# Broadcast loads of B and C in a state-space stage: ten transfers a pair of states, or two over 128 partitions with permuted channels

## The chip, the cores and the metric

The kernel runs on one core of one Trainium2 chip. The metric is the device time of one execution in microseconds. A core has a matrix engine (TensorE, PE in the rows), VectorE (DVE), ScalarE (ACT), GpSimd (POOL) and SyncE (SP), and 16 DMA engines that all queues share. The engines run their own instruction streams and meet only at semaphores.

## The reference

The model is a small macaron of six layers over an input of 4 x 512 x 256 in float32: a routed feed-forward layer, attention, the same feed-forward layer again, a second routed feed-forward layer, a state-space layer (SSM), and the second feed-forward layer again. The change touches only the state-space layer:

```python
zxbc = hidden_states @ in_proj_w.T          # z 512, x 128, Bmat 128, C 512 columns
Bh = jnp.repeat(Bmat.reshape(b, l, HXB, N), REP, axis=2)   # 8 groups -> 32 heads
Ch = C.reshape(b, l, H, N)                                 # 32 heads x 16 states
def step(h, inp):
    xt, dtt, Bt, Ct = inp
    dA = jnp.exp(dtt[..., None] * A)
    h = h * dA + (dtt * xt)[..., None] * Bt[:, :, None, :]
    yt = jnp.einsum('bhpn,bhn->bhp', h, Ct)
    return (h, yt)
y = (y + D * xact) * jax.nn.silu(z)
return y @ out_proj_w.T
```

There are 512 channels (32 heads of 16), each with 16 states. All 16 channels of a head share that head's row of C, and the 64 channels of four neighbouring heads share a row of B.

## The kernel before

Channels lie on the 128 partitions and time (512 steps) on the free axis. The SSM stage is unrolled over 16 units J: 4 batches b times 4 tiles j of 128 channels. A unit has 8 pairs p, each of two states, so there are 128 pairs q = 8 J + p. One pair goes through this pipeline:

- SP, `load_pair`: copies the pair's two rows of B and of C from DRAM into `bb` and `cb`, every row repeated over the partitions that use it. Each partition receives 1024 floats, 4 KB. In tile j, B needs two different sources (partitions 0 to 63 and 64 to 127), C needs eight (16 partitions each). The slots are rings of three (`BSLOTS`).
- ACT, line 1062: `exp(dt * a)` for the two states, into PSUM (ring of two).
- DVE, `times_b` (line 1317): `bx = dtx * bb`. Then `scan` (line 1326): the recurrence over time into `hst` (ring of two). DVE runs `times_b(q+1)` before `scan(q)`.
- POOL, line 572: `hc = hst * cb` (ring of two).
- PE, `total` (line 844): adds the two halves of `hc` into the bank of y with two float32 matmuls.

Once a unit come further steps. PE's projections for the next unit (`job_slots` gives the pair in which each is done); ACT's softplus, convolution activation and gate; POOL's three small steps of the softplus; DVE's `times_x` (line 1307, in pair 7) and `gate_y` (line 1334, in pair 1); and once a batch the output and the next normalisation.

SP's stream is in program order and sets the order of all transfers. For unit J it is `turn_taps(J+1)` (line 412, four small copies of the convolution's input), then the eight `load_pair`s, with `store_c(J+1)` (line 421) after pair 5 and, once a batch, `store_b` after pair 4. In `load_pair` the B loads of pair q wait until `times_b(q-3)` is done (`bx_done`), and the C loads until POOL has finished pair q-3 (`hc_done`). A wait stops all that stands behind it on SP.

`laid_out` arranges the weights on the host: row order of z, x, B and C in `w_in`, parameters by channel, the taps' matrices `convd` and `skipd`, `w_dt`, `w_out`.

Of the kernel before, what the change touches and what calls it, by code (L numbers as in the profile page):

```python
# [5 lines left out]
P = 128  # L6
# [14 lines left out]
BSLOTS = 3  # L21
# [9 lines left out]
def macaron_kernel(nc, a, out):  # L31
    P_, KT, NBATCH, SEQ = a["x"].shape
# [5 lines left out]
    HD = a["wv"].shape[2]  # L38
    HEADS = C // HD
    SCALE = float(HD) ** -0.5  # L40
    HPT = P // HD
# [9 lines left out]
    DI, NST, TAPS = a["w_dt"].shape[1], 16, 4  # L51
# [12 lines left out]
    with ExitStack() as ctx:  # L64
# [21 lines left out]
        w_dt = sb("w_dt", [P, DI])  # L86
        w_out = sb("w_out", [P, JT, C])
# [12 lines left out]
        params = sb("params", [P, NPAR])  # L100
# [26 lines left out]
        b_rows = nc.dram_tensor("b_rows", (NBATCH, P, SEQ), F32, kind="Internal").ap()  # L127
        c_rows = nc.dram_tensor("c_rows", (NBATCH * JT, P, SEQ), F32, kind="Internal").ap()
# [208 lines left out]
        def _(sp):  # L337
# [58 lines left out]
            def ssm():  # L396

                sp.wait_ge(logits_ready, (ROUTED[F1A] + 1) * NBATCH)
                sp.wait_ge(xn_lo, (ROUTED[F1A] + 1) * NBATCH)
                sp.dma_start(convd, a["convd"]).then_inc(ssm_loaded, 16)  # L400
                sp.dma_start(skipd, a["skipd"]).then_inc(ssm_loaded, 16)

                def turn_taps(N):

                    b, j = divmod(N, JT)
                    sp.wait_ge(proj_taken, NTH["x", b])
                    if N >= RING:
                        sp.wait_ge(proj_ready, NTH["conv", N - RING])
                    sp.sem_inc(past_sp, 1)
                    for k in range(TAPS):  # L410
                        late = TAPS - 1 - k
                        sp.dma_start(xtap[GROUP * k:GROUP * (k + 1), N % RING, late:SEQ],
                                     xrow[GROUP * j:GROUP * (j + 1), b % RING, 0:SEQ - late]).then_inc(xtap_in[N % RING], 16)

                def store_b(b):
                    sp.wait_ge(proj_taken, NTH["B", b])
                    sp.dma_start(b_rows[b], brow).then_inc(b_stored, 16)

                def store_c(N):
                    sp.wait_ge(proj_taken, NTH["C", N])  # L420
                    sp.dma_start(c_rows[N], crow).then_inc(c_stored, 16)

                def load_pair(J, p):
                    b, j = divmod(J, JT)
                    q, r = PAIRED * J + p, (PAIRED * J + p) % BSLOTS
                    if p == 0:
                        sp.wait_ge(c_stored, 16 * (J + 1))
                        if j == 0:
                            sp.wait_ge(b_stored, 16 * (b + 1))
                    if q >= BSLOTS:  # L430
                        sp.wait_ge(bx_done, q - BSLOTS + 1)
                    sp.sem_inc(past_sp, 1)
                    for h in range(2):
                        row = (2 * j + h) * NST + 2 * p
                        src = b_rows[b, row:row + 2, :].rearrange("n s -> (n s)").unsqueeze(0)
                        sp.dma_start(bb[64 * h:64 * h + 64, r, :, :].rearrange("p n s -> p (n s)"),
                                     src.broadcast_to([64, 2 * SEQ])).then_inc(bb_in[r], 16)
                    if q >= BSLOTS:
                        sp.wait_ge(hc_done, q - BSLOTS + 1)
                    sp.sem_inc(past_sp, 1)  # L440
                    for h in range(HPT):
                        row = h * NST + 2 * p
                        src = c_rows[J, row:row + 2, :].rearrange("n s -> (n s)").unsqueeze(0)
                        sp.dma_start(cb[HD * h:HD * (h + 1), r, :, :].rearrange("p n s -> p (n s)"),
                                     src.broadcast_to([HD, 2 * SEQ])).then_inc(cb_in[r], 16)

                store_b(0)
                turn_taps(0)
                store_c(0)
                for J in range(JB):  # L450
                    if J + 1 < JB:
                        turn_taps(J + 1)
                    for p in range(PAIRED):
                        load_pair(J, p)
                        at = job_slots(J)
                        if p == 4 and J % JT == JT - 1 and J + 1 < JB:
                            store_b(J // JT + 1)
                        if p == 5 and J + 1 < JB:
                            store_c(J + 1)
# [29 lines left out]
        def _(pool):  # L489
# [49 lines left out]
            def ssm():  # L539

                def lose(N):

                    pool.wait_ge(dt_sub, N + 1)
                    pool.tensor_tensor(sp_e, sp_1, sp_e, ALU.subtract).then_inc(dt_lost, 1)

                def log_part(N):
                    pool.wait_ge(dt_lost, N + 1)
                    pool.tensor_tensor(sp_l, sp_l, sp_e, ALU.subtract).then_inc(dt_sum, 1)

                def positive_part(N):  # L550
                    pool.wait_ge(dt_sum, N + 1)
                    pool.tensor_tensor(dt[:, N % RING, :], dt[:, N % RING, :], sp_l, ALU.add).then_inc(dt_done, 1)

                def scale(b):
                    pool.wait_ge(rstd_ready, SSM_R + b + 1)
                    for k in range(KT):
                        v = xnb[:, b % RING, k, :]
                        pool.tensor_tensor(v, v, sq[:, 0, 0, :], ALU.mult).then_inc(xn_ready, 1)

                scale(0)  # L560
                lose(0)
                log_part(0)
                positive_part(0)
                for J in range(JB):
                    b, j = divmod(J, JT)
                    for p in range(PAIRED):
                        q = PAIRED * J + p
                        pool.wait_ge(scanned, q + 1)
                        pool.wait_ge(cb_in[q % BSLOTS], 16 * HPT * (q // BSLOTS + 1))
                        if q >= RING:  # L570
                            pool.wait_ge(summed, q - RING + 1)
                        pool.tensor_tensor(hc[:, q % RING, :, :], hst[:, q % RING, :, :], cb[:, q % BSLOTS, :, :],  # L572
                                           ALU.mult).then_inc(hc_done, 1)
                        if J + 1 < JB:
                            if p == 2:
                                lose(J + 1)
                            if p == 3:
                                log_part(J + 1)
                            if p == 4:
                                positive_part(J + 1)  # L580
                        if p == 7 and j == 1 and b + 1 < NBATCH:
                            scale(b + 1)
# [511 lines left out]
        def _(dve):  # L1094
# [192 lines left out]
            def ssm():  # L1287
# [21 lines left out]
                def times_b(q):  # L1309

                    r = q % BSLOTS
                    if q % PAIRED == 0:
                        dve.wait_ge(dtx_done, q // PAIRED + 1)
                    dve.wait_ge(bb_in[r], 32 * (q // BSLOTS + 1))
                    if q >= BSLOTS:
                        dve.wait_ge(scanned, q - BSLOTS + 1)
                    dve.tensor_tensor(bx[:, r, :, :], ps[:, DTX_BANK, :].unsqueeze(1).broadcast_to([P, 2, SEQ]), bb[:, r, :, :],  # L1317
                                      ALU.mult).then_inc(bx_done, 1)
# [55 lines left out]
def laid_out(v):  # L1374
# [3 lines left out]
    def two(w):  # L1378
        return np.ascontiguousarray(w.reshape(-1, P, w.shape[-1]).transpose(1, 0, 2))

    def record(gate, up, down):
# [22 lines left out]
    di, nst = v["L1_attn_A_log"].shape  # L1404
    dxb = (w.shape[0] - 2 * di) // 2
    z, xw, bw, cw = np.split(w, [di, di + dxb, di + 2 * dxb])
    jt = di // P
    cols = lambda m: m.reshape(jt, P, -1).transpose(1, 0, 2).reshape(P, -1)
    params = [cols(v["L1_attn_conv_b"]), cols(v["L1_attn_dt_proj_b"]), cols(v["L1_attn_A_log"]),
              np.tile(v["L0_ffn_gate_bias"], (P, 1))]  # L1410
    conv_w = v["L1_attn_conv_w"]
    taps, span = conv_w.shape[1], P // conv_w.shape[1]
    ch = np.arange(di)
    source = ch // (nst * (di // dxb)) * nst + ch % nst
    convd, skipd = (np.zeros((P, di), conv_w.dtype) for _ in range(2))
    for k in range(taps):
        convd[k * span + source % span, ch] = conv_w[:, k]
    skipd[ch % P, ch] = v["L1_attn_D"]
    wk = v["L0_attn_Wk"]
    return {  # L1420
        "x": np.ascontiguousarray(x.reshape(nb, seq, c // P, P).transpose(3, 2, 0, 1)),
# [6 lines left out]
        "w_in": two(np.concatenate([z, xw, bw, cw]).T),  # L1428
        "convd": convd.reshape(P, jt, P), "skipd": skipd.reshape(P, jt, P),
        "w_dtin": two(v["L1_attn_dt_in_proj_w"].T),  # L1430
        "w_dt": np.ascontiguousarray(v["L1_attn_dt_proj_w"].T),
        "w_out": two(v["L1_attn_out_proj_w"].T),
    }


# [15 lines left out]
```

## Time and profile before

| what | us |
|---|---|
| median of 3 runs | 3088.69 (3087.63 to 3093.06) |
| profiled execution, its own time | 3093.87 |
| span of the core in it | 3091.8 |
| SSM stage, first B load issued to last C load issued | 1742.5 to about 2456 |

In the page of the profile, the span is cut into 40 slices of 77.3 us with the busy share of each engine in tenths. The SSM stage fills slices 23 to 31. The granted clock (PEclk) is the TensorE clock in tenths of full speed. "DMA share" is the time that packets took on the core's 16 DMA engines as a share of the stretch, so 1.00 is sixteen packets under way all the time. It can pass 1.00 where packets overlap. "SPq" marks DMA issues on SP's queue; their duration is the time the issuing instruction occupied SP, not the transfer. The landing time runs from the issue to the semaphore.

### The profile page before, as it was taken

Reading aid. Unit: us, or ns where it says so; the run is one execution under the profiler, and the core shown is the slowest. Engines: PE = TensorE matmul, PEld = TensorE weight load, DVE = VectorE, ACT = ScalarE, POOL = GpSimd, SP = SyncE. Lnnn points to the kernel's source line nnn. Section 1 sums busy time; section 2 is a strip of 40 time slices with the busy share of each in tenths; the row PEclk is TensorE's granted clock in tenths of the full one; section 3 lists DMA queues with packets and bytes.
Section 4 is the critical chain, followed back from the end, with each engine's and each line's share of the span. In section 5 each row is a group of like instructions: output and inputs, shape, how many; then the busy total and the mean of one; then the engine's idle time right before and its main releaser. Section 6 shows DMA issues by size and latency. Waiting matters only on the chain. (4 is left out here: it accounts for less than half of the span.)

```text
span 3091.8 us, 34366 instructions
## 1 busy us (share of the span) xinstructions
PE 2684.7 (87%) x10992; PEld 1905.7 (62%) x10992; DVE 1568.4 (51%) x2331; ACT 1196.2 (39%) x2122; POOL 866.1 (28%) x588
## 2 busy tenths in 40 slices
PE   7989899999898979998999566666676689998998
PEld 5867477778586858886888222222222268876887
DVE  3444456556444444444444366666666544444444
ACT  3333333334333333333333454554544233333333
POOL 1313000000031313331333255554554413331332
PEclk8989899999898989998999788888887789998999
DMA  4323000000132423342434499898998824333333
GB/s 137 107 72 95 1 1 0 0 0 0 43 113 66 113 58 113 108 117 64 115 111 114 104 201 202 201 201 199 199 202 197 159 75 116 110 96 87 112 114 100
DMA packets 120730, 326.32 MB, mean 106 GB/s; under 512 B 31712, under 2 KB 33632, under 8 KB 120496
## 3 DMA queue, kind: packets, MB, share of 16 engines
q1 hardware_dynamic: 120624, 325.21, 42.6%
q14 instruction: 76, 0.62, 0.1%
q8 instruction: 30, 0.49, 0.1%
HBM read 312.35 MB, written 8.55 MB: 104 GB/s over the span
## 5 line engine op out<-in xcount | busy, mean ns | idle before, releaser
L612 PE MATMUL ps<-xnh,wslot 128*128 128x512 f32 x3008 | 1020.7, 401 | 49.4 <-ACT arena L905 49.4
L527 POOL TENSOR_TENSOR arena<-arena 128x512 f32<-128x512 f32 x376 | 484.1, 1288 | 1562.3 <-issue 565.6
L612 PEld LDWEIGHTS ps<-xnh,wslot 128*128 128x128 f32 x3008 | 583.8, 194 | 179.7 <-ACT arena L905 31.2
L1214 DVE TENSOR_TENSOR iwl<-arena,iwh 128x512 fp32r<-128x512 f32 x376 | 260.3, 692 | 824.1 <-ACT iwh L910 824.1
L910 ACT ACTIVATE iwh<-arena 128x512 fp32r<-128x512 f32 x376 | 237.6, 632 | 1015.6 <-POOL arena L527 1000.7
L612 PE MATMUL ps<-xnl,wslot 128*128 128x512 f32 x1504 | 601.2, 400 | 0.0
L673 PE MATMUL ps<-iwh,wslot 128*128 128x512 f32 x1504 | 534.3, 397 | 12.9 <-DVE iwl L1214 12.5
L844 PE MATMUL ps<-arena,ident 128*128 128x512 f32 x512 | 316.3, 752 | 205.5 <-POOL arena L572 205.1
L572 POOL TENSOR_TENSOR arena<-arena 128x1024 f32<-128x1024 f32 x128 | 305.7, 2389 | 353.2 <-DVE arena L1326 334.7
L844 PEld LDWEIGHTS ps<-arena,ident 128*128 128x128 f32 x512 | 108.7, 229 | 400.7 <-POOL arena L572 301.8
L673 PEld LDWEIGHTS ps<-iwh,wslot 128*128 128x128 f32 x1504 | 283.8, 189 | 101.0 <-DVE iwl L1214 36.9
L612 PEld LDWEIGHTS ps<-xnl,wslot 128*128 128x128 f32 x1504 | 292.5, 194 | 61.2
L1209 DVE TENSOR_TENSOR arena<-arena,ps 128x512 f32<-128x512 f32 x376 | 257.0, 684 | 102.1 <-PE ps L612 64.8
L1062 ACT ACTIVATE ps<-arena,params 128x511 f32<-128x511 f32 x256 | 166.1, 681 | 365.4 <-DVE arena L1326 365.3
L673 PE MATMUL ps<-iwl,wslot 128*128 128x512 f32 x752 | 294.7, 392 | 0.0
L1326 DVE TENSOR_TENSOR_SCAN arena<-ps,arena 128x1024 f32<-128x1024 f32 x128 | 291.6, 2279 | 0.0
L1317 DVE TENSOR_TENSOR arena<-ps,arena 128x1024 f32<-128x1024 f32 x128 | 156.7, 1224 | 255.5 <-DMA arena<-b_rows 203.5
L968 ACT ACTIVATE arena<-ps,nb 128x128 f32<-128x128 f32 (+3 forms) x256 | 133.3, 524 | 222.4 <-DVE nb L1267 222.3
L905 ACT ACTIVATE arena<-ps 128x512 f32<-128x512 f32 x376 | 218.4, 581 | 1.5 <-PE ps L612 1.4
L747 PE MATMUL ps<-arena 128*128 128x384 f32 (+3 forms) x512 | 192.3, 479 | 3.6 <-ACT arena L968 1.6
L1202 DVE TENSOR_TENSOR wslot<-wraw,wslot 128x768 fp32r<-128x768 f32 x188 | 180.1, 958 | 18.4 <-ACT wslot L917 10.2
L917 ACT ACTIVATE wslot<-wraw 128x768 fp32r<-128x768 f32 x188 | 156.2, 831 | 7.3 <-DMA wraw<-in_rec 7.1
(147 smaller groups left out, 2341.9 us busy)
## 6 DMA issues: line engine op xcount, KB each, us to landing
arena<-route_t SPq DMA_DIRECT2D x328, 256.0 KB, 3.9
wraw<-in_rec SPq DMA_DIRECT2D x188, 384.0 KB, 3.5
arena<-b_rows SPq DMA_DIRECT2D x256, 256.0 KB, 4.4
arena<-c_rows SPq DMA_DIRECT2D x1024, 64.0 KB, 3.6
c_rows<-sq SPq DMA_DIRECT2D x16, 256.0 KB, 3.3
arena<-route_t SPq DMA_DIRECT2D x8, 448.0 KB, 3.7
arena<-route_t SPq DMA_DIRECT2D x8, 384.0 KB, 3.4
arena<-route_t SPq DMA_DIRECT2D x8, 320.0 KB, 5.4
```

Of the source, the lines that this page charges most:

```text
L527: pool.tensor_tensor(iw[:, c, :], prod[:, c, :], wbc[:, r, c, :], ALU.mult).then_inc(weighted, 1)
L572: pool.tensor_tensor(hc[:, q % RING, :, :], hst[:, q % RING, :, :], cb[:, q % BSLOTS, :, :], ALU.mult).then_inc(hc_done, 1)
L612: last = pe.matmul(bank, w, v, start=start and n == 0, stop=stop and n == len(pairs) - 1)
L673: last = pe.matmul(ps[:, 2 * c + k, :], w, v, start=start and n == 0, stop=stop and n == 2, skip_group_check=True)
L747: pe.matmul(ps[:, 4 + u % RING, at * P:(at + n) * P], qT[:, h // HPT, i * P:i * P + P], kpad[:, h % HPT, 0:n * P], start=True, stop=False)
L844: last = pe.matmul(ps[:, Y_BANK, :], ident[:], hc[:, q % RING, i, :], start=False, stop=p == PAIRED - 1 and i == 1, skip_group_check=True)
L905: act.activation(gact[:, c, :], ps[:, 4 + c, :], ACT.Silu).then_inc(silu_done, 1)
L910: act.activation(iwh[:, c, :], iw[:, c, :], ACT.Copy).then_inc(hid_hi, 1)
L1202: dve.tensor_tensor(wslot[:, g % WSLOTS, 1, :], wraw[:, g % RAWS, :], wslot[:, g % WSLOTS, 0, :], ALU.subtract).then_inc(w_lo, 1)
L1209: dve.tensor_tensor(prod[:, c, :], gact[:, c, :], ps[:, 6 + c, :], ALU.mult).then_inc(prod_done, 1)
L1214: dve.tensor_tensor(iwl[:, c, :], iw[:, c, :], iwh[:, c, :], ALU.subtract).then_inc(hid_lo, 1)
L1326: dve.tensor_tensor_scan(hst[:, s, :, :].rearrange("p n s -> p (n s)"), ps[:, 2 * s:2 * s + 2, :].rearrange("p n s -> p (n s)"), bx[:, q % ...
```

## The change

The channels of a tile are laid on the partitions in another order: partition i * 8 + h holds channel i of head h (before, h * 16 + i). The eight heads are also taken such that the group of B is h mod 2. So a walk over the partitions cycles through the eight rows of C, and alternates between the two rows of B. Either can then be written as one transfer whose source pattern is a repeat count, then the 8 (or 2) rows, then 1024 floats. The waits on `cb_in` and `bb_in` count one transfer in place of eight or two. The rest is done on the host. The rows of z and C, the parameters, `convd`, `skipd`, `w_dt` and `w_out` are put in the new order, and no compute instruction of the chip is added, removed or resized. The bytes loaded are the same.

```diff
-                    for h in range(2):
-                        row = (2 * j + h) * NST + 2 * p
-                        src = b_rows[b, row:row + 2, :].rearrange("n s -> (n s)").unsqueeze(0)
-                        sp.dma_start(bb[64 * h:64 * h + 64, r, :, :].rearrange("p n s -> p (n s)"),
-                                     src.broadcast_to([64, 2 * SEQ])).then_inc(bb_in[r], 16)
+                    src = b_rows[b].rearrange("(g n) s -> g n s", n=NST)[2 * j:2 * j + 2, 2 * p:2 * p + 2, :]
+                    src = src.rearrange("g n s -> g (n s)").unsqueeze(0).broadcast_to([P // 2, 2, 2 * SEQ])
+                    sp.dma_start(bb[:, r, :, :].rearrange("p n s -> p (n s)"), src).then_inc(bb_in[r], 16)
                     if q >= BSLOTS:
                         sp.wait_ge(hc_done, q - BSLOTS + 1)
                     sp.sem_inc(past_sp, 1)
-                    for h in range(HPT):
-                        row = h * NST + 2 * p
-                        src = c_rows[J, row:row + 2, :].rearrange("n s -> (n s)").unsqueeze(0)
-                        sp.dma_start(cb[HD * h:HD * (h + 1), r, :, :].rearrange("p n s -> p (n s)"),
-                                     src.broadcast_to([HD, 2 * SEQ])).then_inc(cb_in[r], 16)
+                    src = c_rows[J].rearrange("(h n) s -> h n s", n=NST)[:, 2 * p:2 * p + 2, :]
+                    src = src.rearrange("h n s -> h (n s)").unsqueeze(0).broadcast_to([P // HPT, HPT, 2 * SEQ])
+                    sp.dma_start(cb[:, r, :, :].rearrange("p n s -> p (n s)"), src).then_inc(cb_in[r], 16)
...
-                        pool.wait_ge(cb_in[q % BSLOTS], 16 * HPT * (q // BSLOTS + 1))
+                        pool.wait_ge(cb_in[q % BSLOTS], 16 * (q // BSLOTS + 1))
...
-                    dve.wait_ge(bb_in[r], 32 * (q // BSLOTS + 1))
+                    dve.wait_ge(bb_in[r], 16 * (q // BSLOTS + 1))
...
-    jt = di // P
+    jt, heads = di // P, P // nst
+    by_tile = np.arange(di).reshape(jt, 2, heads // 2, nst)
+    chan = by_tile.transpose(0, 3, 2, 1).reshape(-1)
+    z, cw = z[chan], cw[by_tile.transpose(0, 2, 1, 3).reshape(-1)]
```

On SP, at the end of unit 0 and the start of unit 1, the order of issues before is this (`arena<-b_rows` is a load of B into `bb`, `arena<-c_rows` one of C into `cb`, `arena<-arena` the taps; the sizes are partitions x elements):

```order
L444 DMA arena<-c_rows 16x1024 x7
L412 DMA arena<-arena 32x509 [waits proj_taken,proj_ready]
L412 DMA arena<-arena 32x510
L412 DMA arena<-arena 32x511
L412 DMA arena<-arena 32x512
L436 DMA arena<-b_rows 64x1024 [waits c_stored,bx_done]
L436 DMA arena<-b_rows 64x1024
L444 DMA arena<-c_rows 16x1024 [waits hc_done]
L444 DMA arena<-c_rows 16x1024 x7
```

With the change the same place reads:

```order
L441 DMA arena<-c_rows 128x1x1024 [waits hc_done]
L412 DMA arena<-arena 32x509 [waits proj_taken,proj_ready]
L412 DMA arena<-arena 32x510
L412 DMA arena<-arena 32x511
L412 DMA arena<-arena 32x512
L435 DMA arena<-b_rows 128x1x1024 [waits c_stored,bx_done]
L441 DMA arena<-c_rows 128x1x1024 [waits hc_done]
```

Only the B and C loads differ; their waits stand where they stood, and the taps still come between two units. Further on in unit 1, around the store of C of the next unit, before:

```order
L436 DMA arena<-b_rows 64x1024 [waits bx_done]
L436 DMA arena<-b_rows 64x1024
L444 DMA arena<-c_rows 16x1024 [waits hc_done]
L444 DMA arena<-c_rows 16x1024 x7
L421 DMA c_rows<-sq 128x512 [waits proj_taken]
```

and with the change:

```order
L435 DMA arena<-b_rows 128x1x1024 [waits bx_done]
L441 DMA arena<-c_rows 128x1x1024 [waits hc_done]
L421 DMA c_rows<-sq 128x512 [waits proj_taken]
L435 DMA arena<-b_rows 128x1x1024 [waits bx_done]
L441 DMA arena<-c_rows 128x1x1024 [waits hc_done]
```

One load of B, a wait for POOL, one load of C: that is now all that SP does for a pair. The orders of PE, DVE, ACT and POOL are the same in both kernels.

## Rows read from the trace of the kernel before

**Rows 1.** The page: busy us, DMA share and rate in 40 slices.

```profile
PE 2684.7 (87%) x10992; PEld 1905.7 (62%) x10992; DVE 1568.4 (51%) x2331; ACT 1196.2 (39%) x2122; POOL 866.1 (28%) x588
...
DMA  4323000000132423342434499898998824333333
GB/s 137 107 72 95 1 1 0 0 0 0 43 113 66 113 58 113 108 117 64 115 111 114 104 201 202 201 201 199 199 202 197 159 75 116 110 96 87 112 114 100
```

**Rows 2.** Busy time in stretches: stretch, us, engines, PEclk, DMA share, GB/s.

```profile
1742.50:2458.00 715.50, 470.93 (x820) 174.48 (x819) 459.44 (x298) 344.98 (x476) 364.20 (x178) 0.84 0.94 200
0.00:1742.50 1742.50, 1615.70 (x7659) 1257.05 (x7660) 828.78 (x1589) 630.31 (x1282) 327.22 (x277) 0.94 0.25 69
```

**Rows 3.** Timeline of SP's queue: start us, us, what (SSM stage).

```profile
1742.48 1.15 SPq L436 DMA_DIRECT2D arena<-b_rows  x2
1743.73 3.76 SPq L444 DMA_DIRECT2D arena<-c_rows  x8
...
1784.63 2.45 SPq L412 DMA_DIRECT2D arena<-arena  x4
...
2016.13 1.09 SPq L436 DMA_DIRECT2D arena<-b_rows  x2
2017.34 3.76 SPq L444 DMA_DIRECT2D arena<-c_rows  x8
2021.21 1.09 SPq L436 DMA_DIRECT2D arena<-b_rows  x2
```

**Rows 4.** Waits in the SSM stage: waiter, releaser, us, times, longest.

```profile
SPq L440 <- POOL arena L572: 10.1, 18, 1.7
...
DVE arena L1317 <- DMA arena<-b_rows: 203.5, 113, 4.0
...
PE ps L835 <- DVE arena L1334: 22.0, 12, 3.6
...
POOL arena L572 <- PE ps L844: 18.3, 7, 4.1
```

**Rows 5.** Groups of instructions in the SSM stage: busy us, mean ns, idle before.

```profile
L844 PE MATMUL ps<-arena,ident 128*128 128x512 f32 x502 | 310.0, 751 | 202.5 <-POOL arena L572 202.0
L572 POOL TENSOR_TENSOR arena<-arena 128x1024 f32<-128x1024 f32 x126 | 301.1, 2389 | 350.5 <-DVE arena L1326 332.0 <-PE ps L844 18.3
L1326 DVE TENSOR_TENSOR_SCAN arena<-ps,arena 128x1024 f32<-128x1024 f32 x127 | 289.4, 2279 | 0.0
L1317 DVE TENSOR_TENSOR arena<-ps,arena 128x1024 f32<-128x1024 f32 x128 | 156.7, 1224 | 255.5 <-DMA arena<-b_rows 203.5 <-issue 52.0
...
L1334 DVE TENSOR_TENSOR arena<-ps,arena 128x512 f32<-128x512 f32 x15 | 10.2, 680 | 0.0
```

**Rows 6.** DMA issues by tile: duration ns min/median/max, landing us, then KB and landing.

```profile
L436 SPq DMA_DIRECT2D arena<-b_rows x256: 450/590/848, 1742.5 to 2451.5; - x128
...
DMA to landing us min/median/max: 3.4/4.4/6.2
...
L421 SPq DMA_DIRECT2D c_rows<-sq x16: 333/421/1291, 1739.5 to 2402.2; - x16
...
L359 SPq DMA_DIRECT2D wraw<-in_rec x188: 327/334/1452, 3.5 to 3051.6; - x188
...
wraw<-in_rec SPq DMA_DIRECT2D x188, 384.0 KB, 3.5
...
arena<-route_t SPq DMA_DIRECT2D x8, 448.0 KB, 3.7
```

**Rows 7.** Short stretches: stretch, us, DVE busy, PEclk, DMA share, GB/s.

```profile
13.00:15.00 2.00, 1.42 (x3) 1.00 1.10 441
...
1744.00:1746.00 2.00, 0.00 (x0) 0.50 1.00 277
...
1758.00:1759.00 1.00, 0.81 (x1) 0.50 1.09 176
```

**Rows 8.** Timeline of PE: the matmuls of one pair, four records.

```profile
1758.70 3.78 PE L844 MATMUL ps<-arena,ident 128*128 128x512 f32 x4 [12.16 <-POOL arena L572]
...
1791.01 1.88 PE L844 MATMUL ps<-arena,ident 128*128 128x512 f32 x4
```

More of the change, by code:

```diff
@@ L1406, in laid_out @@
     z, xw, bw, cw = np.split(w, [di, di + dxb, di + 2 * dxb])
-    jt = di // P
+    jt, heads = di // P, P // nst
+    by_tile = np.arange(di).reshape(jt, 2, heads // 2, nst)
+    chan = by_tile.transpose(0, 3, 2, 1).reshape(-1)
+    z, cw = z[chan], cw[by_tile.transpose(0, 2, 1, 3).reshape(-1)]
     cols = lambda m: m.reshape(jt, P, -1).transpose(1, 0, 2).reshape(P, -1)
-    params = [cols(v["L1_attn_conv_b"]), cols(v["L1_attn_dt_proj_b"]), cols(v["L1_attn_A_log"]),
+    params = [cols(v["L1_attn_conv_b"][chan]), cols(v["L1_attn_dt_proj_b"][chan]), cols(v["L1_attn_A_log"][chan]),
               np.tile(v["L0_ffn_gate_bias"], (P, 1))]
@@ L1412, in laid_out @@
     taps, span = conv_w.shape[1], P // conv_w.shape[1]
-    ch = np.arange(di)
-    source = ch // (nst * (di // dxb)) * nst + ch % nst
+    col = np.arange(di)
+    source = chan // (nst * (di // dxb)) * nst + chan % nst
     convd, skipd = (np.zeros((P, di), conv_w.dtype) for _ in range(2))
     for k in range(taps):
-        convd[k * span + source % span, ch] = conv_w[:, k]
-    skipd[ch % P, ch] = v["L1_attn_D"]
+        convd[k * span + source % span, col] = conv_w[chan, k]
+    skipd[col % P, col] = v["L1_attn_D"][chan]
     wk = v["L0_attn_Wk"]
@@ L1430, in laid_out @@
         "w_dtin": two(v["L1_attn_dt_in_proj_w"].T),
-        "w_dt": np.ascontiguousarray(v["L1_attn_dt_proj_w"].T),
-        "w_out": two(v["L1_attn_out_proj_w"].T),
+        "w_dt": np.ascontiguousarray(v["L1_attn_dt_proj_w"][chan].T),
+        "w_out": two(v["L1_attn_out_proj_w"].T[chan]),
     }
```

## The prediction, made before the changed kernel ran

> **What bounds the kernel now.** I read the page first. Outside the SSM stage PE is busy nearly all the time: 1615.7 of the first 1742.5 us [rows 2]. The loads that change are not issued there. In the nine slices of the SSM stage the picture turns: the DMA share goes to 0.8 or 0.9 and the rate stands at about 200 GB/s [rows 1], while none of the four compute engines is full. Over the 715.5 us of the stage PE is busy 471, DVE 459, POOL 364 and ACT 345 us, at a granted clock of 0.84 [rows 2]. So it is fed too slowly, and the waits say by what: DVE's `times_b` waits 203.5 us in 113 waits for the load of B [rows 4]. PE waits 202 us for POOL's product, and POOL 332 us for DVE's scan [rows 5], so both hang on DVE, and DVE on B.
>
> Why is B late? SP's queue shows it. A pair takes 1.09 us for two B issues and 3.76 us for eight C issues, and the next pair's B starts 5.08 us after this one's (from 2016.13 to 2021.21) [rows 3]. SP has nothing between them, and in the whole stage it waits only 10.1 us for POOL [rows 4]. 128 pairs of 5.08 us are 650 us. The taps (2.45 us [rows 3], about 2.6 with the gap) and the store of C (0.42 [rows 6], 0.5 with the gap) make another 50 us over 16 units. That is 700 of 715.5 us: SP issues without rest.
>
> Is SP slow by itself, or held back by full DMA queues? The very first pair answers. At 1742.48 only a few small copies have been issued, and the ten issues already take 1.15 and 3.76 us [rows 3], as in the middle of the stage. So about 0.5 us an issue is SP's own price. But the DMA engines are close behind: the rate is 277 GB/s just after the first B loads went out and 176 GB/s where C loads dominate, at a share of 1.00 and more in both [rows 7]. At the start of the kernel, where whole 128-partition loads run, the same engines move 441 GB/s at 1.10 [rows 7]. Packets of the narrow loads take longer. Both limits stand within a few per cent of each other, and the edit has to lift both to gain.
>
> **Part 1, fewer issues.** SP goes from ten issues a pair to two. The new form is not in the trace. From below: a 128-partition load of distinct rows takes 0.33 us and a store 0.42 [rows 6]. From above: twice a 64-partition B issue, 1.18 us [rows 6]. I take 0.6, nearest to the B issue, a repeated row like the new one. A pair then costs SP 1.2 to 1.4 us, in place of 5.08. SP stops being the limit.
>
> **Part 2, the shape of the transfers.** The bytes stay: 128 partitions x 4 KB x 2 is 1.05 MB a pair. At 441 GB/s that is 2.4 us, at 277 it is 3.8, at today's 200 it is 5.2. I expect the upper rates, because a wide load has been seen at 441 and a broadcast row over 112 partitions (448 KB) lands in 3.7 us, hardly later than 384 KB of distinct rows in 3.5 [rows 6]. So repeating a source row costs little; writing few partitions is what is slow.
> The Trainium skill, "SBUF — State Buffer", section "Door 1: The DMA port swizzle", puts a number on it: 16 partitions reach four of sixteen DMA ports (104 GB/s measured there), 64 partitions eight (196), 128 all (328 at 1 MiB). By that page the new pair would take about 3.2 us of DMA, an estimate, inside my two bounds; no run here has shown it yet.
>
> **Part 3, what is late next.** With SP free, the ring of three slots binds. The C load of pair q waits for POOL on pair q-3, and B of pair q+1 stands behind it on SP. Follow the loop from the end of POOL's product q-3: SP wakes (0.1 us, my allowance), issues C(q) (0.6), issues B(q+1), which lands; then `times_b(q+1)` 1.22, `scan(q)` 2.28, and POOL's product q 2.39 [rows 5]. For B's landing I start from 3.7 us for 448 KB [rows 6]. 64 KB more at 441 GB/s is 0.15, the longer issue 0.27, and C's 512 KB just ahead in the same queues is up to 0.6: between 3.9 and 4.7, and I take 4.5. The loop is 0.1 + 0.6 + 4.5 + 1.22 + 2.28 + 2.39 = 11.1 us for three pairs, 3.70 us a pair. DVE alone needs 1.22 + 2.28 = 3.50 us a pair, so DVE is just hidden behind the loop, or just is the bound.
> Per unit of eight pairs: 8 x 3.70 = 29.6. The taps stand between C of pair 7 and B of the next unit, and the ring has no slack left to hide them: 2.6. The store of C: 0.5. `gate_y` on DVE lies between `times_b` and `scan`: 0.68. POOL waits for PE's sum 18.3 us over 16 units today [rows 4]; with less slack I keep all of it, 1.1. `times_x` (pair 7) falls into the wait for the late B and costs nothing; if B were early it would cost 0.7. The host's new order costs nothing: the four compute engines have the same instructions in the same order. Sum: 34.5 us a unit, 552 us for 16. The stage is 715.5 today, so it loses 163 us.
>
> **The result.** From the profiled execution's 3093.9 us that gives 2931; from the median of 3088.7, 5 us lower, 2926. I forecast 2926.
>
> **Rival A, the DMA engines stay the limit (no change).** Their share is 0.94 of the stage [rows 2]. If 200 GB/s were set by reading the same rows over and over, and not by the narrow destinations, 1.05 MB would still take 5.24 us: 8 x 5.24 is 41.9, with 0.5 MB of taps and stores 44.5 a unit, 712 us, thus 3085. For it: the share near 1. Against it: the 448 KB broadcast, and 277 GB/s in this very stage.
> The Trainium skill, "DMA: Bandwidth & Descriptors", section "Issuing engines are not separate DMA queues", speaks for this rival: time on the issuing sequencer is usually small relative to the DMA itself, so saving it would be worth little. The trace disagrees for these transfers of 64 and 256 KB, with SP issuing 4.85 of every 5.08 us.
>
> **Rival B, slower.** In the new loads neighbouring partitions read different rows, 32 KB apart, eight of them in turn for C. No row of before has this source pattern. If it drives the rate under 1.05 MB / 5.58 us = 188 GB/s (5.58 is the whole stage over 128 pairs), the kernel loses. At 150 GB/s a pair takes 7.0 us, 8 x 7.0 + 2.6 = 58.6 a unit, 938 us, and 3311 in all. Against it: each packet is still a contiguous 4 KB.
>
> **Rival C, PE becomes the bound.** The sum of a pair takes 1.88 us at full clock and 3.78 where the clock was granted at 0.50, its 1.2 GHz level [rows 7, 8]. PE's 471 us were taken at a mean of 0.84. If the mean falls to 0.75, they become 527; with today's 22 us of the skip term (line 835) waiting for `gate_y` [rows 4] and as much again, my allowance for other waits of an engine that works in order, the stage is about 571: 2944. For it: PE would be busy over 85% of the time and it works in order. Against: the clock has stood at 0.94 where PE was busier [rows 2].
>
> **Rival D, DVE alone.** If issues and landings are at the low bounds (0.35 and 3.9), the loop is 10.2 us, 3.4 a pair, and DVE's 3.50 counts: 8 x 3.50 + 2 x 0.68 + 1 for taps is 30.4 a unit, 486 us, thus 2859.
>
> **How the numbers follow.** Forecast 0.68, rival C 0.14, D 0.06, A 0.06, B 0.06. The high end of the forecast itself: C issue 1.2, landing 5.2, so a loop of 12.4 us or 4.13 a pair; 33.0 + 3.1 + 0.7 + 3.3 for PE = 40.1 a unit, 642 us, 3015. The low end is rival D with a little less, 2855. The range 2855 to 3015 leaves out A and B and the tails, under 2 in 10. About 0.2% is what a measurement of this kernel can tell from no change. Faster: 0.88; same: 0.06 (A); slower: 0.06 (B).
>
> **What would show it.** (1) SP's issues of B and C last 0.4 to 1.2 us, and SP now waits for POOL on most pairs; if issues pass 2.5 us, part 1 fails. (2) The rate in the stage rises to some 260 GB/s, with a DMA share clearly under 0.94; a share near 1 at 200 GB/s is rival A. (3) B lands in 3.9 to 4.7 us. (4) A pair takes 3.7 us, DVE is busy over 80% of the stage, and its wait for B is under 60 us, most of it at the taps. (5) The granted clock stays at 0.84 or more; lower, with POOL waiting for PE well over 18 us, is rival C. (6) The stretch before the stage stays at its 1742 us [rows 2]. The prediction is wrong if the wide transfers are not faster per byte, or if the loop through SP is longer than its terms.

## The result, and the profile after

| | before | after |
|---|---|---|
| median, us | 3088.16 (4 runs) | 2953.48 (4 runs, 2948.38 to 2957.50) |
| ratio to before | | 0.9561, 95% interval 0.954 to 0.9582 |
| span of the profiled execution, us | 3091.8 | 2954.4 |
| first B load issued to last C load issued | 1742.5 to about 2456 | 1740.9 to 2318.1 |

The kernel is 4.4% faster, 135 us. The forecast was 2926 us, the range 2855 to 3015. All of the gain lies in the SSM stage, which went from 713 to 577 us. The stretch before it is the same to 2 us.

The page of the changed kernel, in the lines that answer to [rows 1]:

```profile
PE 2632.9 (89%) x10992; PEld 1891.2 (64%) x10992; DVE 1566.0 (53%) x2331; ACT 1195.2 (40%) x2122; POOL 866.5 (29%) x588
...
DMA  4323000000032323443344448888889344423443
GB/s 143 112 63 112 1 1 0 0 0 0 0 100 75 100 75 94 111 113 96 83 112 112 115 123 245 253 241 249 249 249 240 100 116 112 112 75 106 112 111 103
```

The busy times of DVE, ACT and POOL are the same to 3 us, as they should be with the same instructions. The rate in the stage is about 250 GB/s where it was 200. The busy times of the stretches (stretch, us, PE, PEld, DVE, ACT, POOL, granted clock, DMA share, GB/s), against [rows 2]:

```profile
0.00:1742.50 1742.50, 1615.71 (x7661) 1256.40 (x7662) 829.62 (x1590) 631.29 (x1283) 328.12 (x277) 0.94 0.25 69
1742.50:2320.00 577.50, 418.16 (x815) 160.59 (x814) 454.92 (x296) 341.92 (x474) 361.21 (x176) 0.91 0.89 247
```

PE is busy 418 us where it was 471. Its mean granted clock rose from 0.84 to 0.91, which by itself would make 435; where the rest comes from is not shown. The DMA share hardly moved, 0.94 to 0.89.

SP's queue, against [rows 3]; first the issue durations in ns (min/median/max), then a piece of the timeline:

```profile
L435 SPq DMA_DIRECT2D arena<-b_rows x128: 534/537/647, 1740.9 to 2311.8; - x128
...
DMA to landing us min/median/max: 2.0/5.9/9.8
...
L441 SPq DMA_DIRECT2D arena<-c_rows x128: 518/519/626, 1741.6 to 2318.1; - x128
...
1759.38 0.52 SPq L441 DMA_DIRECT2D arena<-c_rows  x1
1760.01 0.54 SPq L435 DMA_DIRECT2D arena<-b_rows  x1
1762.69 0.52 SPq L441 DMA_DIRECT2D arena<-c_rows  x1
1763.26 0.58 SPq L421 DMA_DIRECT2D c_rows<-sq  x1
1763.95 0.55 SPq L435 DMA_DIRECT2D arena<-b_rows  x1
1767.79 0.52 SPq L441 DMA_DIRECT2D arena<-c_rows  x1
```

Two issues of 0.5 us a pair, and then SP stands still for 2 to 3.5 us. What for is in the waits of the stage (waiter, releaser, us, times, longest), against [rows 4]:

```profile
SPq L438 <- POOL arena L568: 366.2, 119, 8.3
...
DVE arena L1313 <- DMA arena<-b_rows: 99.3, 81, 3.5
...
POOL arena L568 <- PE ps L840: 13.3, 8, 3.2
```

SP now waits 366 us for POOL, where it was 10. DVE's wait for B halved, from 203.5 to 99.3 us, and did not vanish. POOL waits for PE no more than before.

### The profile page after: what moved, and what is told of

Its sections match the earlier page's. It is cut to its first block and busy times, and to the rows that moved or that the text cites. A ratio compares the mean times of both kernels' runs of the same rounds, so it can differ in the third digit from the quotient of the medians.

```text
span 2954.4 us, 33342 instructions
## 1 busy us (share of the span) xinstructions
PE 2632.9 (89%) x10992; PEld 1891.2 (64%) x10992; DVE 1566.0 (53%) x2331; ACT 1195.2 (40%) x2122; POOL 866.5 (29%) x588
## 5 line engine op out<-in xcount | busy, mean ns | idle before, releaser
L669 PE MATMUL ps<-iwh,wslot 128*128 128x512 f32 x1504 | 533.8, 397 | 12.9 <-DVE iwl L1210 12.4
L840 PE MATMUL ps<-arena,ident 128*128 128x512 f32 x512 | 278.3, 673 | 133.5 <-POOL arena L568 132.9
L840 PEld LDWEIGHTS ps<-arena,ident 128*128 128x128 f32 x512 | 98.7, 207 | 306.1 <-POOL arena L568 216.5
L1313 DVE TENSOR_TENSOR arena<-ps,arena 128x1024 f32<-128x1024 f32 x128 | 156.2, 1220 | 121.8 <-DMA arena<-b_rows 99.3
```

The lines of the kernel that those rows point to most:

```text
L669: last = pe.matmul(ps[:, 2 * c + k, :], w, v, start=start and n == 0, stop=stop and n == 2, skip_group_check=True)
L840: last = pe.matmul(ps[:, Y_BANK, :], ident[:], hc[:, q % RING, i, :], start=False, stop=p == PAIRED - 1 and i == 1, skip_group_check=True)
```

## The experiments

Each kernel was timed beside the kernel before on the same chip; the ratio is to that. Between these rounds the kernel before moved only from 3085.7 to 3089.4 us, so times of different rounds can be compared to within a few us. For comparing profiles I use one stretch of every kernel, 1800 to 2200 us, which lies inside the SSM stage of all of them. Its columns are those above.

### Was SP's issuing the old bound, or the bytes?

In the kernel before, the B and C loads were cut to half their length after the first three pairs, so half of each later pair's data is left out. The edit of C, with that of B alike and not shown:

```diff
+                        n_ = 2 * SEQ if q < BSLOTS else SEQ
-                        sp.dma_start(cb[HD * h:HD * (h + 1), r, :, :].rearrange("p n s -> p (n s)"),
-                                     src.broadcast_to([HD, 2 * SEQ])).then_inc(cb_in[r], 16)
+                        sp.dma_start(cb[HD * h:HD * (h + 1), r, :, :].rearrange("p n s -> p (n s)")[:, 0:n_],
+                                     src[:, 0:n_].broadcast_to([HD, n_])).then_inc(cb_in[r], 16)
```

> The kernel before, with every B and C load from the fourth pair on cut to the first 512 of its 1024 floats per partition (the second state of each pair keeps old data, so part of the computation is left out). The ten issues a pair stay, the bytes halve. Theory SP (the old kernel was bound by SP's ten issues): a pair still takes about 5.07 us of issuing, the time stays within 1% of 3088 us, the DMA rate in the stage falls to about 100 GB/s. Rival (the narrow transfers on the DMA engines were the limit): the stage shrinks from 715 us towards 560, the time falls under 2960 us. If both were limits of equal size, the SP theory's figure appears.

Measured: 3076.72 us, ratio 0.9968 (0.9955 to 0.9981). The stretch of the kernel before, and then of this one:

```profile
1800.00:2200.00 400.00, 269.27 (x491) 101.86 (x491) 260.50 (x171) 203.20 (x278) 208.79 (x103) 0.88 0.92 201
```

```profile
1800.00:2200.00 400.00, 276.41 (x494) 104.11 (x494) 262.46 (x173) 206.55 (x283) 212.53 (x105) 0.86 0.41 108
```

Half the bytes, a share of 0.41 in place of 0.92, and DVE does 173 instructions in place of 171. SP's queue shows why nothing is gained: the issues last as long as before, and B follows B after 5.07 us, where it was 5.08:

```profile
2016.49 1.09 SPq L437 DMA_DIRECT2D arena<-b_rows  x2
2017.69 3.75 SPq L446 DMA_DIRECT2D arena<-c_rows  x8
2021.56 1.09 SPq L437 DMA_DIRECT2D arena<-b_rows  x2
```

The old kernel did not wait for bytes (all that halving them gave is the 0.3%). SP's ten issues were the bound, and a share of 0.92 to 0.94 was no proof of the contrary.

### And after the change?

The same cut in the changed kernel:

```diff
-                    src = src.rearrange("h n s -> h (n s)").unsqueeze(0).broadcast_to([P // HPT, HPT, 2 * SEQ])
-                    sp.dma_start(cb[:, r, :, :].rearrange("p n s -> p (n s)"), src).then_inc(cb_in[r], 16)
+                    src = src.rearrange("h n s -> h (n s)")[:, 0:n_].unsqueeze(0).broadcast_to([P // HPT, HPT, n_])
+                    sp.dma_start(cb[:, r, :, :].rearrange("p n s -> p (n s)")[:, 0:n_], src).then_inc(cb_in[r], 16)
```

> The changed kernel, with every B and C load from the fourth pair on cut to 512 of its 1024 floats per partition (the second state of each pair keeps old data). Issues and waits stay, the bytes halve. Theory (the transfer time of 1.05 MB a pair, through B's landing time of 5.9 us in the loop over three slots, sets the pair of 4.5 us): B lands in about 3.5 us, the loop is 0.1 + 0.5 + 3.5 + 5.9 = 10 us for three pairs, DVE's 3.5 us a pair takes over, the stage is about 490 us and the time about 2865 us. Rival (the loop is bound by issue, PE or POOL and not by bytes): above 2930 us.

Measured: 2889.81 us, ratio 0.9365 (0.9345 to 0.9385), 64 us under the changed kernel. B lands in 4.0 us, not the 3.5 expected, and DVE's wait for it is 35.5 us:

```profile
arena<-b_rows SPq DMA_DIRECT2D x125, 256.0 KB, 4.0
...
DVE arena L1315 <- DMA arena<-b_rows: 35.5, 34, 3.6
```

So with SP free the bytes do count. The rival (issue, PE or POOL) falls. The time lies 25 us above the 2865 expected, and the landing 0.5 us above its term. DVE still waits for B here, so it is not yet the only bound.

### Which load is slow?

First B, then C, read from 128 different rows in place of two or eight repeated ones (of C the edit is the same with `cb` and `a["w_in"][:, 1, ...]`). The model's own values of B or of C are left out of these kernels:

```diff
-                    sp.dma_start(bb[:, r, :, :].rearrange("p n s -> p (n s)"), src).then_inc(bb_in[r], 16)
+                    sp.dma_start(bb[:, r, :, :].rearrange("p n s -> p (n s)"), a["w_in"][:, 0, 0:2 * SEQ]).then_inc(bb_in[r], 16)
```

> The changed kernel, with the B loads reading 128 different rows of 4 KB (of the input projection's weights, so the values of B are wrong) in place of two rows repeated 64 times; same bytes, same destination. Theory R2 (the two-row source of B is what moves at about 220 GB/s while the rest moves at 400): B lands in under 5 us, the rate of the stage rises above 270 GB/s and the time falls to about 2900 us. Theory R8 (the eight-row source of C is the slow one): within 10 us of 2953. Theory R0 (the repeated source costs nothing): no change, and none in distinct_c either.

> The changed kernel, with the C loads reading 128 different rows of 4 KB (of the input projection's weights, so the values of C are wrong) in place of eight rows repeated 16 times; same bytes, same destination. Theory R8: C lands in under 4.5 us, the time falls to about 2900 us. Theory R2: within 10 us of 2953. Theory R0: no change, and none in distinct_b either.

Measured: 2946.45 us for B (0.9541, 0.9508 to 0.9574) and 2907.61 us for C (0.9412, 0.9383 to 0.9442). B alone is not told apart from the changed kernel (B lands in 5.8 us there), C alone gives 46 us. So of the three theories it is R8 that holds: the eight-row source of C is the slow one. With distinct rows for C, C lands in 4.0 and B in 5.0 us (5.2 and 5.9 in the changed kernel):

```profile
arena<-b_rows SPq DMA_DIRECT2D x128, 512.0 KB, 5.0
arena<-in_w_in SPq DMA_DIRECT2D x128, 512.0 KB, 4.0
```

Not all of the 46 us is the rate. With distinct rows SP's issue of C is shorter too, 0.33 us in place of 0.52:

```profile
L439 SPq DMA_DIRECT2D arena<-in_w_in x128: 327/334/546, 1741.2 to 2273.6; - x128
```

That is 0.19 us once in a loop of three pairs, an estimate of 8 us over 128 pairs.

Stretches of one microsecond show the rate itself. The changed kernel (stretch, us, DVE busy, clock, share, GB/s) alternates between about 240 and about 400 GB/s at a share near 1 in both:

```profile
1870.00:1871.00 1.00, 1.00 (x1) 1.00 0.93 240
1871.00:1872.00 1.00, 1.00 (x1) 1.00 1.00 358
1872.00:1873.00 1.00, 0.06 (x1) 1.00 1.05 422
1873.00:1874.00 1.00, 0.00 (x0) 1.00 0.99 238
```

The kernel with distinct rows for C keeps the upper rate for several microseconds:

```profile
1876.00:1877.00 1.00, 0.02 (x1) 1.00 0.94 373
1877.00:1878.00 1.00, 1.00 (x1) 1.00 1.00 410
1878.00:1879.00 1.00, 1.00 (x2) 1.00 1.02 406
1879.00:1880.00 1.00, 1.00 (x1) 1.00 1.03 422
```

### Is it the distance between the eight rows?

In the changed kernel the eight sources lie 32 KB apart. Here the sixteen rows of a pair are neighbours; the new order is made on the host, in the rows of C's weights:

```diff
-                    src = c_rows[J].rearrange("(h n) s -> h n s", n=NST)[:, 2 * p:2 * p + 2, :]
-                    src = src.rearrange("h n s -> h (n s)").unsqueeze(0).broadcast_to([P // HPT, HPT, 2 * SEQ])
+                    src = c_rows[J, 16 * p:16 * p + 16, :].rearrange("(h n) s -> h (n s)", n=2)
+                    src = src.unsqueeze(0).broadcast_to([P // HPT, HPT, 2 * SEQ])
```

> The changed kernel, with the order of the C rows in DRAM changed (on the host, in the weights): the sixteen rows of a pair lie side by side, so the eight sources of a C load are one block of 32 KB, where they lay 32 KB apart before. Full result, same bytes, same repeats, same destination. Theory pitch (the 32 KB step between the eight sources is what holds C at about 240 GB/s): as with distinct rows for C, 2908 us within 8. Rival repeat (sixteen engines reading the same few rows at once is what is slow): within 8 us of 2953.

Measured: 2948.81 us, 0.9551 (0.9538 to 0.9564). The pitch theory's 2908 falls. C lands in 5.4 us (5.2 in the changed kernel). A small effect of the rows' distance is not excluded by this run; it comes back under `best`.

### Does the order on SP matter?

B of pair q+1 is issued before SP waits for POOL to load C of pair q (`load_b` and `load_c` hold the two parts of the old `load_pair`):

```diff
+                def load_pair(J, p):
+                    if J == 0 and p == 0:
+                        load_b(0, 0)
+                    if PAIRED * J + p + 1 < PAIRED * JB:
+                        load_b(*divmod(PAIRED * J + p + 1, PAIRED))
+                    load_c(J, p)
```

> The changed kernel, with SP issuing the B load of pair q+1 before it waits for POOL to issue the C load of pair q. Same loads, same slots. Theory loop (B stands behind a wait for POOL, and its landing closes a loop of three pairs): DVE's wait for B falls from 99 us to under 30, the bound becomes the DMA engines at 250 to 277 GB/s or DVE: 3.8 to 4.2 us a pair, 2900 to 2925 us. Rival (the DMA engines at a share of 0.89 are the bound already, order does not matter): within 10 us of 2953.

Measured: 2940.19 us, 0.9513 (0.95 to 0.9526): 13 us under the changed kernel, not the 30 to 50 expected, and a little outside the rival's figure. DVE's wait for B did not fall to under 30 us either; it is as long as before. The profile shows why (the wait over the stage, then the stretch):

```profile
DVE arena L1323 <- DMA arena<-b_rows: 102.2, 101, 3.2
...
1800.00:2200.00 400.00, 302.68 (x602) 116.01 (x602) 321.75 (x210) 250.28 (x345) 257.26 (x127) 0.94 1.02 248
```

B is issued early, but it lands only 10.4 us later. The DMA engines have work all the time (share 1.02), and the rate is 248 GB/s, the same as without the reordering. 1.05 MB at 248 GB/s are 4.2 us a pair. So the loop through SP and the DMA engines were two bounds of nearly the same size in the changed kernel. Without the loop, the engines are the bound.

### What limits the engines?

The same reordered kernel, with distinct rows for both loads, and then with the repeated pattern from that same tensor. Both leave the model's values of B and C out. The edits of the C load (B's are alike):

```diff
-                    sp.dma_start(cb[:, r, :, :].rearrange("p n s -> p (n s)"), src).then_inc(cb_in[r], 16)
+                    sp.dma_start(cb[:, r, :, :].rearrange("p n s -> p (n s)"), a["w_in"][:, 1, 0:2 * SEQ]).then_inc(cb_in[r], 16)
```

```diff
-                    src = c_rows[J].rearrange("(h n) s -> h n s", n=NST)[:, 2 * p:2 * p + 2, :]
-                    src = src.rearrange("h n s -> h (n s)").unsqueeze(0).broadcast_to([P // HPT, HPT, 2 * SEQ])
+                    src = a["w_in"][0:8, 1, 0:2 * SEQ].unsqueeze(0).broadcast_to([P // HPT, HPT, 2 * SEQ])
```

> As b_first (B of pair q+1 issued before the wait for POOL), but both B and C read 128 different rows of 4 KB of the input projection's weights, so their values are wrong; bytes, destination and issues as in b_first. Theory repeat (sixteen DMA engines reading the same few rows hold the rate at 250 GB/s): the engines can move 350 to 400 GB/s, a pair needs 2.7 to 3.0 us of them, DVE's 3.5 us a pair becomes the bound, the DMA share falls well under 0.9, the stage is about 500 us and the time 2860 to 2885 us. Rival (the rate is limited by something else than the source, such as the destination or this queue): the share stays near 1 at 250 GB/s and the time within 10 us of 2940.

> As open_distinct, from the same tensor of weights, but with the pattern of the changed kernel: two rows repeated 64 times for B, eight rows repeated 16 times for C (values wrong). Theory repeat: as b_first, 2940 within 10, share near 1, rate near 250 GB/s. Rival place (rows written by the kernel itself to DRAM are slow to read, rows of an input are not): as open_distinct, 2860 to 2885 us.

Measured: 2834.30 us for distinct rows (0.9185, 0.917 to 0.92), 2925.70 us for repeated ones (0.9486, 0.9467 to 0.9505). The stretch of the first, then of the second:

```profile
1800.00:2200.00 400.00, 332.10 (x725) 130.25 (x723) 394.70 (x259) 290.97 (x407) 318.11 (x156) 1.00 0.88 306
```

```profile
1800.00:2200.00 400.00, 314.08 (x637) 120.51 (x637) 338.87 (x220) 262.38 (x362) 270.47 (x133) 0.94 1.00 260
```

With distinct rows DVE is busy 394.7 of 400 us. That is the floor of this stage, and the engines carry 306 GB/s, as much as DVE asks for. The time is below the 2860 to 2885 expected, because a pair takes DVE 3.31 us from scan to scan and not 3.5 (a piece of its timeline):

```profile
1901.52 2.28 DVE L1328 TENSOR_TENSOR_SCAN arena<-ps,arena 128x1024 f32<-128x1024 f32 x1
1903.72 1.20 DVE L1319 TENSOR_TENSOR arena<-ps,arena 128x1024 f32<-128x1024 f32 x1
1904.83 2.28 DVE L1328 TENSOR_TENSOR_SCAN arena<-ps,arena 128x1024 f32<-128x1024 f32 x1
```

The DMA share of 0.88 is hardly the fall to "well under 0.9" that was expected. With the pattern of repeats, from the same tensor, they stop at 260 GB/s with a share of 1.00. The repeated pattern costs 91 us here, and since DVE binds with distinct rows, the engines' own loss may be larger. The 14 us between 2926 and 2940, just outside the 10 allowed, are all that is left for reading rows that the kernel itself wrote to DRAM, with whatever else differs between the two kernels (`open_repeat` reads the same rows for every pair).

### Is it that all engines start with the same row?

Two kernels try to get some of that back with full results. `best` issues B first and has the rows of a pair side by side, for C as above and for B too. `skew` stores C's rows five times in a chain, and each group of eight partitions begins two blocks further on (its permutation of the channels on the host is not shown):

```diff
+                    at = c_rows[J, p]
+                    src = bass.AP(at.tensor, at.offset, [[4 * SEQ, P // HPT], [2 * SEQ, HPT], [1, 2 * SEQ]])
...
-                    sp.dma_start(c_rows[N], crow).then_inc(c_stored, 16)
+                    for copy in range(COPIES):
+                        sp.dma_start(c_rows[N, :, copy], crow).then_inc(c_stored, 16)
```

> Both: the pair's rows of C and of B side by side in DRAM, and B of pair q+1 issued before the wait for POOL. Full result. Theory pitch plus loop: transfers near 350 GB/s are 3.0 us a pair, DVE's 3.5 us a pair is the bound, a stage of 490 to 510 us, 2865 to 2885 us. If only the loop counts, 2900 to 2925; if only the pitch, about 2908; if neither, 2953.

> As best, with the eight rows of C reached in a skewed order: the rows of a pair are stored five times side by side in DRAM, and the load's source starts two blocks of 4 KB later for each group of eight partitions, so that neighbouring groups of partitions, and so the sixteen DMA engines, begin with different rows (channels are permuted to match). Full result; every row is still read sixteen times; the extra stores are 1 MB more a unit. Theory lockstep (the rate falls because the engines read the same row at the same moment): C's 512 KB go from 2.2 to about 1.6 us of the DMA engines, a pair from 4.3 to about 3.8 us with the stores, the time is 2870 to 2900 us. Rival count (how often a row is read in all is what matters, or B alone sets it): the stores add 4 us a unit at 250 GB/s, 2930 to 2990 us.

Measured: `best` 2928.22 us, 0.9478 (0.9464 to 0.9492); `skew` 3010.58 us, 0.9748 (0.9727 to 0.9769). `best` beats both kernels, by 25 us against the changed one. But its expectation of 2865 to 2885 is missed, since the rows' distance and the order on SP both give only a little. `best` differs from the reordered kernel (2940.19 us on the same chip) by the rows' order alone, and the intervals of the two ratios do not overlap: with the engines as the bound, side by side is worth some 12 us.

`skew` is 82 us slower than `best`. Its four more stores a unit are 1.05 MB, 4.2 us at 250 GB/s and 67 us in all. The rest has two signs in the trace. The first C load of a unit waits for the stores, 23.2 us in all. And for 10% of the 400 us exactly eight packets are under way, which `best` has practically never (counted from the packets' start and duration): a store now has a destination whose outermost dimension is 8, the eight pairs. The wait, then the stretch, whose 252 GB/s hold the stores too:

```profile
SPq L443 <- DMA c_rows<-sq: 23.2, 13, 2.9
...
1800.00:2200.00 400.00, 278.05 (x554) 110.44 (x554) 293.22 (x193) 230.04 (x316) 237.50 (x118) 0.88 0.94 252
```

Because of the stores the time alone can't judge the lockstep theory, but the packets can. A packet of 4 KB took 251 ns on average in the stretch of `skew`, 259 in `best` and 187 in the kernel with distinct rows. So a different starting row for each group does not lift the rate to that of distinct rows, and the lockstep theory falls. In this kernel a block is read by at most four groups of partitions and not by sixteen, and that did not help either. What it is about the repeated sources that holds the engines at 250 GB/s (the number of reads of a row, or that all reads fall into a small piece of DRAM) stays open.

### Does the width of the destination count?

Each load in two over 64 partitions; first both B and C, then B alone. The edit of B:

```diff
+                    for h in range(2):
-                        src = src.rearrange("g n s -> g (n s)").unsqueeze(0).broadcast_to([P // 2, 2, 2 * SEQ])
-                    sp.dma_start(bb[:, r, :, :].rearrange("p n s -> p (n s)"), src).then_inc(bb_in[r], 16)
+                        src = src.rearrange("g n s -> g (n s)").unsqueeze(0).broadcast_to([P // 4, 2, 2 * SEQ])
+                        sp.dma_start(bb[64 * h:64 * h + 64, r, :, :].rearrange("p n s -> p (n s)"), src).then_inc(bb_in[r], 16)
```

> The changed kernel, with each B and each C load split into two over 64 partitions each, with the same alternating sources: four issues a pair, about 2.2 us of SP, so SP is not the bound. Theory width (a load over 64 partitions moves at well under the rate of one over 128): B's landing grows above 6.5 us, the rate in the stage falls under 235 GB/s, 2990 us or more. Rival (width costs nothing, only the count of issues did): C and B issue takes 1.1 us each, the loop grows by 0.5 to 1 us for three pairs, 2965 to 2985 us with a rate as now.

> The changed kernel, with only the B load split into two over 64 partitions each (sources alternate as before); C stays one load. Three issues a pair, about 1.75 us of SP. In the kernel halves the C halves had a source whose slowest dimension is 8, which may have put them on fewer DMA engines; here no load has that. Theory width (64 partitions are slow to write): B's 512 KB take about 2.4 us in place of 1.5 us of the DMA engines, the loop of three pairs grows by 1.5 us, about 3010 us. Rival (width is free, halves was slow through its C loads): the loop grows by the 0.6 us of the added issue alone, 2965 to 2985 us.

Measured: `halves` from 3158.00 to 3234.86 us in four runs, each of them above the kernel before (3167.93 us in the profiled one; they lie too far apart for a ratio); `halves_b` 3000.15 us, 0.9719 (0.9703 to 0.9735). The stretch of `halves`, then of `halves_b`:

```profile
1800.00:2200.00 400.00, 263.28 (x446) 98.86 (x445) 235.06 (x154) 182.37 (x252) 188.12 (x93) 0.82 0.72 182
```

```profile
1800.00:2200.00 400.00, 285.01 (x560) 109.14 (x561) 297.20 (x194) 230.91 (x319) 240.01 (x120) 0.93 0.99 229
```

`halves` is not a clean test: 182 GB/s come at a share of only 0.72, so engines stood idle with work queued. The Trainium skill has a rule that fits ("DMA: Bandwidth & Descriptors", section "Why a DMA increments its semaphore by 16 and not by 1"): the number of engines is the largest one up to 16 that divides the slowest dimension of both sides. That dimension is 8 in the source of C's halves, so eight engines. The trace agrees: exactly eight packets are under way for 39% of the 400 us, against 1% in `halves_b` (counted as above), and the share stands at a half for whole microseconds:

```profile
1957.00:1958.00 1.00, 1.00 (x2) 0.34 (x1) 1.00 (x1) 0.98 (x3) 0.00 (x0) 0.50 0.52 139
1958.00:1959.00 1.00, 1.00 (x3) 0.44 (x2) 0.58 (x1) 1.00 (x1) 0.34 (x1) 0.50 0.50 139
```

`halves_b` has no such load. The share is 0.99, the rate 229 GB/s in place of 249, and the time 47 us more, above the 2965 to 2985 of an added issue alone and near the 3010 of the width theory. The reordered kernel moved 248 GB/s with its engines as full (1.02), so narrow destinations are slower per byte: 8% of the rate when B alone is narrow. The direction is that of the Trainium skill ("SBUF — State Buffer", section "Door 1: The DMA port swizzle"), by which 64 partitions reach eight of the sixteen ports; what it states for a single transfer was not tested here.

## Why the prediction was right, and where it missed

- **What bounded the kernel: right.** SP's ten issues; shown by the run with half the bytes (3076.72 us). That the DMA engines stood within a few per cent behind was not tested.
- **Part 1, the price of an issue: right.** 0.54 and 0.52 us against 0.6 taken, in bounds of 0.33 to 1.18.
- **Part 3, the loop: right in kind.** SP waits for POOL in 119 of 125 possible pairs, with B behind it. But the loop was not the only bound: with it gone the gain was 13 us, because the DMA engines need 4.2 us a pair at 248 GB/s, which the prediction had at 2.4 to 3.8.
- **B's landing, the term that failed.** I took 4.5 us out of 3.9 to 4.7 and it is 5.9, outside. With it, the loop by its terms is 0.1 + 0.52 + 5.9 + 1.22 + 2.28 + 2.39 = 12.4 us, 4.14 a pair and 33.1 a unit, where 29.6 stood. The measured unit is 577 / 16 = 36.1 us. That leaves 3.0 us of a unit for the other items (taps, store, `gate_y`, POOL's wait), where 4.9 stood. The two errors have opposite signs: 3.5 us too little in the loop, 1.9 too much beside it, 1.6 us a unit or 26 us of the 27 between 2926 and 2953. The sum closes by construction, since the 3.0 us is a remainder and was not measured. That the two errors partly cancel is luck.
- **Why the landing was too short.** The step was "repeating a source row costs little", read from one transfer of 448 KB that lands in 3.7 us [rows 6]. The landing of a single transfer hides the rate: 32 KB land in 1.9 us (C in the kernel before with half the bytes) and 64 KB in 2.0 (the first three of the taps before), so most of a short landing does not depend on size. The runs put the price of the repeated pattern at 46 us for C alone and at 91 us once the loop is out of the way. I had allowed up to 0.6 us for C's transfer ahead of B.
- **Part 2, the rate.** 247 GB/s against the 260 named as a sign, inside the bounds of 200 and 441. The DMA share of 0.89 is not "clearly under 0.94", so that sign failed. "Repeating a source row costs little; writing few partitions is what is slow" is wrong in its first half: repetition costs 46 to 91 us. The second half holds for B in two narrow loads, 47 us with the added issue in it.
- **Rival A was half right.** The DMA engines have a ceiling that comes from repeated rows, as it said. It lies at 250 GB/s and not at 200, so it took part of the gain and not all. What the Trainium skill ("DMA: Bandwidth & Descriptors", section "Issuing engines are not separate DMA queues") states for it, that the issuing time is usually small relative to the transfer, did not hold for the old kernel: SP issued 4.85 of every 5.08 us, and half the bytes moved the time by 0.3%.
- **Rival B** did not happen at the price I gave. The full 128-partition loads ran at 250 GB/s. The rows' distance of 32 KB costs some 12 us where the engines are the bound, and nothing that could be told from noise in the changed kernel.
- **Rival C** did not happen. The clock was 0.91 and POOL's wait for PE fell from 18.3 to 13.3 us.
- **Rival D** was out of reach because of the landing. The run with distinct rows went below it, at 2834 us: its `times_b` and scan overlap by about 0.1 us at each change, which puts DVE's floor at 3.31 us a pair and not at the 3.50 I had added up.
- **Signs 4 and 6.** A pair takes 4.5 us (577 / 128), not 3.7. DVE is busy 455 of 577 us, 79%, just under the 80; its wait for B is 99 us, not under 60. So sign 4 failed. The stretch before the stage kept its time, so sign 6 held.

## What to carry to other kernels

Count the issues on the queue and multiply by the duration of one: if that fills the stage, fewer transfers are worth far more than fewer bytes, whatever the DMA share says. Then redo the sum for the new order of waits, since a load that stands behind a wait on the same queue brings its whole landing time into the loop. And do not take the rate of a broadcast load from the landing of a single transfer: price it with the queue full, or halve the bytes and look.

## What the runs showed of the hardware

- A DMA share of 0.92 fell to 0.41 with half the bytes while the time moved by 0.3%. The share says that packets are under way, not that the engines are the bound.
- Loads of 128 partitions from two and eight repeated rows of 4 KB stop at 248 to 260 GB/s with a share of 1.00 to 1.02. Loads of 128 distinct rows carried 306 GB/s in the same place, with DVE as the bound. With distinct rows for C alone, the rate stays above 400 for three 1 us stretches in a row; in the changed kernel it touches 422 in one and falls to 238 in the next.
- An issue on SP took 0.52 to 0.54 us for a load of 128 x 4 KB with a repeated source. The eight issues of 16 x 4 KB took 3.76 us together, 0.47 each. The price goes with the count of issues, hardly with their size: at half the bytes the eight took 3.75. A load of C from 128 distinct rows took 0.33.
- A load whose source has 8 as its slowest dimension came with a DMA share of 0.72 at 182 GB/s and with exactly eight packets under way for 39% of the time, and the kernel with it was slower than the one with ten issues a pair.
